# Whole-tile transposes, an earlier copy of row maxima, paced blanking, two GpSimd drains and a per-pair last norm in an AdaLN attention and mixture-of-experts kernel

### What does this kernel compute?

```python
h = layernorm(x) * (1 + ca) + sa
x = x + ga * attn(h)          # 16 heads of 16, window of 64 keys behind each query,
                              # plus attention to 64 pooled latents (8 heads), gated per head
h = layernorm(x) * (1 + cb) + sb
x = x + gb * moe(h)           # 16 experts, top 1, capacity 320 rows each
# moe: probs = softmax(h @ gate_w.T); each expert takes its first 320 tokens;
#      y = relu(rows @ w1[e]) @ w2[e] (256 -> 1024 -> 256), times the gate's probability
```

### Which lines change?

The rows of an expert are transposed as three whole tiles of 128 rows into 128 columns each; the lower half of the third tile is set to zero once. SyncE sends the maxima of heads 8 to 15 ahead of the third of four stack fills, where it sent them ahead of the fourth. The ten blank blocks are sent two in the first step and then one in each of the slots 7, 9, 11 and 13 of the steps of batches 0 and 1, each behind the scores of its slot, where they were sent three, four and three at a time. GpSimd drains once at the start of the step "last" and once in expert 13. In the last batch the statistics are taken pair by pair behind the residual, and the norm with its modulation is done in two passes of fused operations instead of a normalisation and two further operations on each pair.

```diff
--- before.py
+++ after.py
@@ -339,6 +339,7 @@
             ao_ready, x1_ready, x1_stored = sig("attn_out_ready", 2), sig("x1_ready", 2), sig("x1_stored", 1, 16)
             xres_in, modbc_in = sig("x_again_in", 1, 16), sig("mod_bc_in", 1, 16)
             h2n_ready, h2_ready, h2t_ready = sig("h2_norm_ready", 2), sig("h2_ready", 2), sig("h2_t_ready", 2)
+            h2s_ready = sig("h2_scaled", NT)
             lg_ready, lge_ready, oh_ready, slot_ready = sig("lg_ready", 1), sig("lg_exp_ready", 1), sig("onehot_ready", 1), sig("slot_ready", 1)
             scattered = sig("scattered", NT, 16)
             loc_ready = sig("loc_ready", 1)
@@ -936,6 +937,7 @@
                                         bc(mod_bc[:, 0:1, :], [P, 2, D]), ALU.mult).then_inc(ao_ready.sem, 1)
                         if job.kind == "epi":
                             add_residual(dve, v, b, j)
+                            last_stats(b, j)
 
                     def second_stats(b):
                         dve.wait_ge(x1_ready.sem, x1_ready.at(b, 2))
@@ -943,6 +945,31 @@
 
                     def second_norm(b):
                         norm_apply(dve, x1, h2, b, rstd2_ready, h2n_ready, 2)
+
+                    def last_stats(b, j):
+
+                        dve.wait_ge(x1_ready.sem, x1_ready.at(b, j + 1))
+                        for t in (2 * j, 2 * j + 1):
+                            v.bn_stats(ln_raw[:, t, :], x1[:, t, :]).then_inc(ln2_chain.sem, 1)
+                        if j == 1:
+                            v.memset(ln_ve[:, :], EPS).then_inc(ln2_chain.sem, 1)
+                            dve.wait_ge(ln2_chain.sem, ln2_chain.at(b, NT + 1))
+                            for t in range(NT):
+                                v.bn_aggr(ln_mv[:, t, :], ln_raw[:, t, :]).then_inc(ln2_chain.sem, 1)
+                            dve.wait_ge(ln2_chain.sem, ln2_chain.at(b, 2 * NT + 1))
+                            v.tensor_tensor(ln_ve[:, :], ln_ve[:, :], ln_mv[:, :, 1], ALU.add).then_inc(var2_ready.sem, 1)
+
+                    def last_norm(b):
+
+                        for t in range(NT):
+                            v.scalar_tensor_tensor(h2[:, t, :], x1[:, t, :], ln_mv[:, t, 0:1], mod_bc[:, 1, :], ALU.subtract, ALU.mult
+                                                   ).then_inc(h2s_ready.sem, 1)
+                        dve.wait_ge(rstd2_ready.sem, rstd2_ready.at(b, 1))
+                        for t in range(NT):
+                            dve.wait_ge(h2s_ready.sem, t + 1)
+                            last = v.scalar_tensor_tensor(h2[:, t, :], h2[:, t, :], ln_rs[:, t:t + 1], mod_bc[:, 2, :], ALU.mult, ALU.add)
+                            if t % 2:
+                                last.then_inc(h2_ready.sem, 1)
 
                     def job_LG(job, b, p, j):
                         r = full(job)
@@ -1153,12 +1180,12 @@
                         if kind == "pro" and slot == 0:
                             first_norm(0)
                         if kind in ("mid", "last", "epi"):
-                            if slot == NORM2:
+                            if slot == NORM2 and kind != "epi":
                                 second_stats(s - 1)
-                            if slot == NORM2 + 1 and kind != "mid":
+                            if slot == NORM2 + 1 and kind == "last":
                                 second_norm(s - 1)
-                                if kind == "epi":
-                                    modulate(dve, v, s - 1)
+                            if slot == NORM2 + 1 and kind == "epi":
+                                last_norm(s - 1)
 
                     def tail(kind, s, c, slot):
                         b = norm_batch(kind, s, slot, NORM1 + 1)
@@ -1206,6 +1233,8 @@
                                                  bounds_check=SLOTS - 1, oob_is_err=False).then_inc(scattered.sem, 16)
 
                     def head(kind, s, c, slot):
+                        if slot == 0 and kind == "last":
+                            g.drain()
                         if slot == 0 and kind in ("mid", "last", "epi"):
                             add_latent(pool, g, s - 1, 1)
                         b = norm_batch(kind, s, slot, NORM1)
@@ -1321,7 +1350,7 @@
                             b, p = s + 1, 1 - c
                             if slot == 4:
                                 for m in range(4):
-                                    if m == 3 and kind != "pro":
+                                    if m == 2 and kind != "pro":
                                         max_beside_q(s, c, 1)
                                     fill_stack(b, p, m)
                             if slot == 8:
@@ -1334,11 +1363,10 @@
                                     sp.dma_start(mod_d.rearrange("b r (h d) -> (b r h) d", h=KD), mod_rows).then_inc(sem("mod_stored"), 16)
                                 if kind == "pro":
                                     sp.wait_ge(sem("zero_set"), 1)
-                                    zero_slots(sp, range(3))
-                                elif kind == "first":
-                                    zero_slots(sp, range(3, 7))
-                                elif is1(s):
-                                    zero_slots(sp, range(7, N_ZERO))
+                                    zero_slots(sp, range(2))
+                        if slot in (7, 9, 11, 13) and (kind == "first" or is1(s)):
+                            sp.wait_ge(s2_full.sem, s2_full.at(s, slot))
+                            zero_slots(sp, [2 + 4 * s + (slot - 7) // 2])
                         if kind in ("mid", "last", "epi"):
                             b, p = s - 1, 1 - c
                             if slot == 0:
@@ -1398,6 +1426,7 @@
             res_in, gb_in = ([esig(f"{name}{i}", per, 16) for i in range(2)] for name, per in (("residual_in", 3), ("gb_in", 3)))
             index_ready, token_ready = esig("gate_index_ready", 1), esig("token_index_ready", 1)
             last_added = sem("last_rows_added")
+            lower_blank = sem("lower_rows_blanked")
             y_out = [esig(f"y_out{i}", 3, 16) for i in range(2)]
             xs_e = xs_d.rearrange("(e s) d -> e s d", e=E)
 
@@ -1460,11 +1489,13 @@
                     def transpose_rows(j, p, e):
 
                         pe.wait_ge(xg_in[p].sem, xg_in[p].at(j, 3))
-                        if not (isinstance(e, int) and e == 0):
+                        if isinstance(e, int) and e == 0:
+                            pe.wait_ge(lower_blank, 2)
+                        else:
                             pe.wait_ge(xt_split.sem, xt_split.at(e - 1, KD))
                         for k in range(KD):
                             for i, (s0, n) in enumerate(ST):
-                                last = mm(XT[k][:, s0:s0 + n], xg[p][0:n, i, k * P:(k + 1) * P], ident[0:n, 0:n],
+                                last = mm(XT[k][:, s0:s0 + P], xg[p][:, i, k * P:(k + 1) * P], ident[:, :],
                                           start=True, stop=True, is_transpose=True)
                         last.then_inc(xt_full.sem, 1)
 
@@ -1626,6 +1657,8 @@
                                 dve.wait_ge(y_weighed.sem, y_weighed.at(e, i + 1))
                                 v.tensor_tensor(y_s[p][0:n, i, :], y_s[p][0:n, i, :], res[p][0:n, i, 0:D], ALU.add).then_inc(last_added, 1)
 
+                    for i in range(2):
+                        v.memset(xg[i][SR[2]:P, 2, :], 0.0).then_inc(lower_blank, 1)
                     for i in range(W1P):
                         split_w1(0, 0, i)
                     split_rows(0)
@@ -1664,6 +1697,8 @@
                         gather_gates(e, p)
                         if kind != "first":
                             rows_out(e - 1, 1 - p)
+                        if kind == "noload" and p == 1:
+                            g.drain()
 
                     expert_steps(pool, run)
                     for i in range(3):
```

### What does the profiler show before the change?

How to read it: one execution, slowest core, us unless ns; L and a number is a source line. 1 busy time by engine, 2 the same in 40 slices (tenths; PEclk the granted TensorE clock), 3 DMA queues, 4 the chain that set the end, 5 groups by cost and what they waited for, 6 DMA issues and landing times. The chain is left out here.

```text
span 812.9 us, 22679 instructions
## 1 busy us (share of the span) xinstructions
PE 688.8 (85%) x9045; PEld 584.3 (72%) x9045; DVE 562.5 (69%) x1545; ACT 342.6 (42%) x722; POOL 348.0 (43%) x354
## 2 busy tenths in 40 slices
PE   4687879889889898999899875249999999999992
PEld 4465657657667677677677654249999999999992
DVE  6837657777978977888869574357667757765751
ACT  3203434344444443444445342046456546645630
POOL 3202014334335435343344343204766765676673
PEclk9858989899999999999999999569999999999996
DMA  8583794855335236144243236165676667566310
GB/s 220 158 186 91 189 189 123 202 150 145 109 127 145 89 126 185 57 141 140 101 119 91 102 131 200 56 205 169 217 216 205 225 200 224 185 225 202 99 61 26
DMA packets 98891, 122.57 MB, mean 151 GB/s; under 512 B 8813, under 2 KB 87752, under 8 KB 98802
## 3 DMA queue, kind: packets, MB, share of 16 engines
q1 hardware_dynamic: 92146, 103.42, 45.1%
q0 software_dynamic: 6656, 17.89, 6.0%
HBM read 64.31 MB, written 28.45 MB: 114 GB/s over the span
## 5 line engine op out<-in xcount | busy, mean ns | idle before, releaser
L807 ACT ACTIVATE p_t<-bank 128x512 f32<-128x512 f32 x128 | 76.4, 598 | 170.5 <-PE bank L644 170.5
L1590 DVE SCALAR_TENSOR_TENSOR h_l<-bank,h_h 128x320 fp32r<-128x320 f32 x128 | 62.6, 489 | 77.0 <-ACT h_h L1551 72.5
L1179 POOL TENSOR_TENSOR parts<-rest,parts 128x512 bf16<-128x512 f32 x32 | 37.2, 1164 | 116.0 <-DVE parts L871 116.0
L993 DVE TENSOR_REDUCE nmx<-bank 128x4 f32<-128x384 f32 x128 | 67.6, 553 | 25.0 <-PE bank L612 24.3
L1474 PE MATMUL bank<-h_h,w_h 128*128 128x320 f32 x256 | 80.7, 315 | 0.8 <-issue 0.4
L1474 PE MATMUL bank<-xt_h,w_h 128*128 128x320 f32 x256 | 79.9, 312 | 1.5 <-DVE xt_l L1585 1.5
L1474 PE MATMUL bank<-xt_h,w_l 128*128 128x320 f32 x256 | 79.7, 311 | 0.0
L1474 PE MATMUL bank<-xt_l,w_h 128*128 128x320 f32 x256 | 79.7, 311 | 0.0
L1474 PE MATMUL bank<-h_l,w_h 128*128 128x320 f32 x256 | 79.1, 309 | 0.0
L1474 PE MATMUL bank<-h_h,w_l 128*128 128x320 f32 x256 | 79.0, 309 | 0.0
L642 PE MATMUL bank<-mask_k,ident_b 128*128 128x512 bf16 x128 | 51.2, 400 | 22.8 <-DMA q_stack_or_weights<-mx_t 17.5
(11 more groups left out here) (232 smaller groups left out, 1921.9 us busy)
## 6 DMA issues: line engine op xcount, KB each, us to landing
q_stack_or_weights<-in_L_ffn_w SPq DMA_DIRECT2D x32, 1024.0 KB, 7.2
q_stack_or_weights<-parts SPq DMA_DIRECT2D x96, 128.0 KB
k_stack<-parts SPq DMA_DIRECT2D x96, 128.0 KB, 2.4
expert_in<-zero SPq DMA_DIRECT2D x10, 1030.0 KB, 13.0
residual<-expert_in SPq DMA_DIRECT2D x16, 259.0 KB
xin<-in_L_attn_x SPq DMA_DIRECT2D x8, 512.0 KB, 4.0
rows<-in_L_attn_x SPq DMA_DIRECT2D x8, 512.0 KB, 3.7
out_rows<-rows SPq DMA_DIRECT2D x8, 512.0 KB, 3.6
```

The lines of the kernel that those rows point to most:

```text
L807: nc.scalar.activation(p_t[slot % NPT][:, :], S2[slot % 2][:, :], ACT.Exp).then_inc(exp_ready.sem, 1)
L993: v.tensor_reduce(nmx[:, :, h], S1[n % 2][:, 0:NT * SEEN].rearrange("p (t j) -> p t j", t=NT), AX_X, ALU.max, negate=True).then_inc(s1_fre ...
L1179: g.tensor_tensor(parts[m][:, 2, :], rest[m % 2][:, :], parts[m][:, 1, :], ALU.subtract).then_inc(p3_ready.sem, 1)
L1590: v.scalar_tensor_tensor(h_l[:, m, :], UP[m % NU][:, 0:CAP], 0.0, h_h[:, m, :].bitcast(F32), ALU.max, ALU.subtract).then_inc(h_split.sem, 1)
```

### What were the times without the change?

| what | value |
|---|---|
| median of three runs | 818.64 us |
| profiled execution, own time | 814.6 us |
| span of its trace | 812.9 us |
| PE busy | 688.8 us (85%) |
| DVE busy | 562.5 us (69%) |
| ACT busy | 342.6 us (42%) |
| POOL busy | 348.0 us (43%) |
| PE busy in 170 to 450 us, granted clock | 254.0 of 280 us, 0.98 to 1.00 |
| PE busy in 575 to 590 us, granted clock | 15.00 of 15.00 us, 1.00 |
| mean granted TensorE clock | 0.935 |

### Faster or slower?

The kernel now needs 2.8% less time.

The changed kernel takes 794.33 us (792.58 to 796.41, four runs) against 818.03 us for the kernel before (812.98 to 821.68, four runs). The ratio is 0.9715, 95% interval 0.9658 to 0.9773, so about 23 us less. The span of the profiled execution fell from 812.9 to 792.2 us, 20.7 us.

What follows compares the result with a forecast made beforehand. TensorE was taken to set the time almost everywhere. Transposes 5, maxima 10, pacing 1, last batch 2 and drains 4 us sum to 22 us, giving 797 us, between 787 and 809.

Steps and rivals of the forecast that it cites:

- Drains: Ends of both parts: early drains take GpSimd's queue settling out of both; 4 us, the least sure term.
- Whole tiles: Expert row transposes: whole tiles save 0.33 us in each of 16 experts, 5 us, all on the path.
- Earlier copy of the row maxima: Attention: TensorE's 17.5 us of waits for the maxima should vanish; a little over half counted, 10 us.
- Pacing of the blank rows: Blank-row transfers: sending them in two steps takes pressure from the queues, perhaps 1 us.
- Norm of the last batch: Before the last batch's transposes: one pass moves beside GpSimd's power, one is dropped; 2 us, on the path.
- The feared stall: Second step, slot 13: GpSimd's scatter waits for blank blocks, with drains stalling the stream; 824 us, slower given 0.04.

### Why was the prediction right on the time, and where it was not?

The forecast was 797 us, faster; 794.3 us came. The main cause of the gain is that GpSimd settles most of its indirect DMAs in two early drains, and no longer in the drain that ends each of the two parts, for which every other engine waits. With the two drains alone the kernel took 803.94 us against 816.15 us (12.7 us by the ratio, 9.7 to 15.7). The drains at the ends of the parts shrank from 2.68 to 0.71 us and from 7.89 to 1.27 us, and the stretches behind the last indirect DMA of each part with them, from 6.19 to 4.19 us and from 10.40 to 3.80 us, together 8.6 us. Next come the early copy and the paced blank rows together, 9.8 us by the ratio (5.6 to 14.0), the whole tiles, 3 us, and the norm of the last batch, 1.8 us.

- **Drains: mechanism right, size half.** The forecast took the idle ends for GpSimd settling its queue and counted 4 us. It was 8.5 us in the changed kernel, because the time at an end grows by about 0.08 us with every indirect DMA since the last drain, and the two drains left 8 of 32 and 15 of 96. With the second drain moved from expert 13 to expert 1, 87 of 96 were left and the end took 9.65 us. In expert 13 the drain holds only GpSimd, which nobody needs there. The two ends of the profile before pointed the right way: 96 against 32 DMAs, 4.2 us apart, is 0.07 us for each and some 7 us for the 105 that the early drains take.
- **Whole tiles: right in kind, too large.** The forecast counted 0.33 us for each of 16 experts, 5 us, all on the path. The transposes did fall from 0.99 to 0.66 us. An expert became only 0.23 us shorter (15.92 to 15.69 us) and the part 3 us. About half of the missing 0.1 us is that the products behind the transposes now start when VectorE has written the last tile of their input (`h_l`), a limit just behind the old one; the products themselves grew by 0.06 us, for which no cause was found. With the whole tiles alone the ratio was 0.9962. The Trainium skill, in "TensorEngine Tiling (Array Packing)", section Key Properties, says that a change of the tiling mode drains TensorE. The trace agrees for a change of rows: in the kernel before, TensorE went 0.17 us without a weight load ahead of each load of 64 rows and 0.07 us behind it, and such gaps are gone with whole tiles.
- **Earlier copy of the row maxima: the step that failed.** The forecast gave it 10 us, a little over half of the 17.5 us that TensorE waited for the maxima. In the steady steps it is worth next to nothing: 9.1 us of waits for the maxima in five places became 9.2 us of waits for `gk_bd` in five places, the latent keys that VectorE writes. Four steps took 217.04 us with the early copy against 217.58 us without, both with paced blank rows. With the early copy alone the kernel gained 4.0 us (1.1 to 6.9) by the ratio, in total. In such a step TensorE had waited 1.46 us for the maxima and then 0.51 us for `gk_bd`; afterwards it waited 2.01 us for `gk_bd`. The sum names the release time of the second. The forecast did say that VectorE was close behind, and allowed half for it; the allowance was far too small.
- **Pacing of the blank rows: too small.** It was counted as 1 us. With the pacing alone the first attention step starts 3 us earlier, since the copies of the first maxima stood behind three blocks of 1 MB and now stand behind two; by the second step 0.7 us of that lead were left in that trace, and the ratio was 0.996. With pacing and early copy together it was 0.9881, about 9.8 us (5.6 to 14.0). In the traces of the full change the stretch up to the last batch is 7.4 us shorter. So the pair comes out near the 11 us that was counted for it, but not by the way that was forecast: the steady steps hold 0.5 us of it. The rest should lie in the first steps, where the queue of SyncE was relieved; it was not located there, because the granted clock differs between the traces.
- **Norm of the last batch: right.** 2 us were counted, 1.8 us came (11.94 to 10.12 us from the output projection's product to the gate logits). The first fused pass (1.67 us) runs beside GpSimd's power (1.22 us), as was said.
- **The feared stall** of GpSimd behind the late blank blocks exists, but is small. GpSimd waits 8.1 us there; with the old blanking it waited 0.9 us in the kernel before and 5.4 to 5.6 us in three kernels with other edits. It may take back a part of the lead: the tenth exponential of the second step starts 11.05 us ahead of before, the third step 8.8 us, the fourth 6.4 us; the clock was granted at 0.97 in the third step, against 1.00 before, so this is not the stall alone. It stays far from the 27 us that would have been needed.

The total came out well because two errors of size with opposite signs met: the copy in the steady steps too high, the drains and the pacing too low. That is luck in part, and the gains do not add up exactly: 12.7, 9.8 and 3.1 us by the ratios and 1.8 us for the norm, which is read from the traces and was not run alone, against 23.3 us for all (18.6 to 28.0). Open is how the first part's gain splits between copy and pacing: identical code reached the last scatter at 523.5, 528.0 and 532.8 us in three traces (the first with a drain in the last step), with different granted clocks on the way, and that spread is as large as the gain.

### What carries over to other kernels?

Look behind the last indirect DMA of a block: if the next block or the end comes several microseconds later, behind a long DRAIN of GpSimd, and the stretch is longer where more of them were issued, a drain of GpSimd in a place where nobody waits for it, as late as possible, takes that time off the path. Before a wait is counted as gain, add to it the next wait of the same engine within a few instructions: the second one's releaser may be the real limit, and then nothing is won. When a large background transfer shares a queue, look at the small urgent one right behind it: here three copies took 5.11 us to issue behind three blocks of 1 MB and 2.44 us behind two.

### What did the runs show that was not expected?

- GpSimd's drain at the end of a part took 7.89, 7.16, 2.68, 1.27 and 0.71 us with 96, 87, 32, 15 and 8 indirect DMAs since the last drain: 0.082 us each, and next to nothing besides. In the middle of the experts, GpSimd stood idle for 6.8 us with 81, which fits that line, but for 4.6 us with nine, which does not. There the last stores before the drain took 6.0 us to land in the kernel before, and 2.0 us at the later place; that the drain waits for their landing would explain it, but was not tested.
- Taking 1.17 us of work out of VectorE's row ahead of the operation that TensorE waited for changed that wait by nothing, since the work stood in a gap of 1.1 us in which VectorE waited for GpSimd.
- A steady attention step (the fourth to the sixth) took 54.3 to 54.8 us at a granted clock of 1.00, and 56 us where the clock fell for a stretch (0.94 and 0.89 between 310 and 330 us in the kernel before), with the same instructions; the wait of 2 us for `gk_bd` was there in steps of either kind.
